# Third weights scaled one step later, moments taken behind the maxima, in a gated cross-attention and mixture-of-experts kernel

## The chip, the cores and the metric
The kernel runs on one core of a Trainium2 chip. The metric is the device time of one execution in microseconds. Five engines work from queues of their own: TensorE (PE, its weight loads PEld), VectorE (DVE), ScalarE (ACT), GpSimd (POOL) and SyncE (SP), which only issues transfers.

## The reference
Sixteen sequences of 256 rows and 256 columns go through two gated branches.

The attention is called as `xattn(q=ctx, c=ln(x))` and takes its queries from the second argument:

```python
Q = ln(x) @ wq; K = ctx @ wk; V = ctx @ wv
x = x + tanh(g_xattn) * softmax(Q @ K.T) @ V
xt = ln(x)                                # 4096 rows
w, idx = top_k(xt @ Wg.T, 2)              # 8 experts, 2 for each row
y[e] = (silu(xt @ W1[e].T) * (xt @ W2[e].T)) @ W3[e].T      # 704 hidden
x = x + tanh(g_ffn) * sum over the two experts of w * y
```

## The kernel before
**Two stages.** The first runs 16 steps, n = 0 to 15, one sequence each. The second runs over pairs of 128-row tiles, each pair of one expert, and some single tiles. In the first stage the weights of the eight experts are also prepared: every fp32 weight matrix is split into a high and a low fp16 half, behind a scale by a power of two that comes from the sum of its squares. First and second weights (`w12`) take a step each: W1 of expert e in the even step 2e, W2 in the odd step 2e + 1. The third weights (`w3`) of expert e are prepared in the odd step 2e + 1.

**How w3 is prepared.** The input tile `w3_in` (128 x 1536 fp32, one buffer) is loaded by three transfers on SP's queue (L434 to L438). ScalarE squares it with a sum along each row (squares3, L689 to L693), TensorE sums over the partitions with a matmul against ones (weight_sum3, L875 to L879), VectorE makes the exponent and the scale (scales, L1057, L1059), ScalarE writes the high half (high3, L678), VectorE the low half, input times scale minus high half (lo3, L1084). The next load waits for lo3. `w12` goes the same way with two buffers: squares L686, scales, hi12 L722, lo12 L1077.

**The order.** Every engine's instructions are written out by hand, and an engine does them in that order; semaphores join the engines. In a step n:
- SP loads x of n + 4, the context of n + 2, w12 of n + 2 (which waits for lo12(n)) and, in an odd step, w3 of the next expert (which waits for lo3 of the same step).
- TensorE: z = the context's product with wq wk^T (L821), values' projection, the transposes of the probabilities of n - 1, weight_sum(n), scores(n), weight_sum3 in an odd step, rank, values(n - 1), the transposes of x of n + 1 (L814).
- ScalarE: copies of z, v and the turned probabilities out of PSUM, squares3 in an odd step, the issue of a finished sequence's store, hi12(n), the exponents of n (L672), the copy of x turned (L727), high3 in an odd step, squares(n + 1).
- VectorE: first_moments(n + 2) (layer norm 1: L1103, L1108), second_moments of an earlier sequence (layer norm 2: L1180, L1184), the scale of w12, maxima(n) (L1157 to L1161, which needs the scores and GpSimd's rstd), slots (L1142 to L1151), the scale of w3 in an odd step, choose (top two experts, L1192 to L1216), residual(n - 1) (L1165, L1171), lo12(n), lo3 in an odd step. Step 14 also plans the first pairs (full_pairs, L1241 to L1264).
- GpSimd: deviations (var_eps L550, L551, rstd L553) for the maxima of n + 1, low_rows (normed rows of layer norm 2 as two fp16 halves: L583 to L592), scatter (four indirect transfers to the rows' places by expert, L573).

`AT_STEP` says at which step a sequence is routed (2, 3, 5, 6, 8, 9, 11, 12, 14 and 15 for sequences 0 to 9). The second stage starts when the rows of sequences 0 to 7 are scattered; in it, TensorE's products to the hidden layer are L949, to the output L981. Its first matmuls need ScalarE's copy of the gathered rows (copy_turned, L699), which stands behind high3 of the last expert in ScalarE's queue.

Of the kernel before, what the change touches and what calls it, by code (L numbers as in the profile page):

```python
# [23 lines left out]
def gated_cross_attention_and_experts(nc, x, ctxT, g_xattn, g_ffn, wqT, wkT, wv, WgT, W1T, W2T, W3T, out):  # L24
# [15 lines left out]
    B, S, D = x.shape  # L40
# [32 lines left out]
    AT_STEP = {2: 0, 3: 1, 5: 2, 6: 3, 8: 4, 9: 5, 11: 6, 12: 7, 14: 8, 15: 9}  # L73
# [23 lines left out]
    with ExitStack() as ctx:  # L97
# [284 lines left out]
        def live(m):  # L382
            return 0 <= m < B
# [27 lines left out]
        @block.sync  # L411
        def _(sp):
            def load_x(m):

                if m >= RING:
                    sp.wait_ge(s_xn2, m - RING + 1)
                    sp.wait_ge(s_x2st[m % 2], 16 * ((m - RING) // 2 + 1))
                sp.dma_start(xa[:, x_at(m):x_at(m) + KT, 0:D], x_v[m]).then_inc(s_x[m % RING], 16)

            def load_ctx(m):  # L420

                at_least(sp, s_v, m - 1)
                sp.dma_start(ctx_s[:, m % 2], ctx_v[m]).then_inc(s_ctx[m % 2], 16)

            def load_w12(m):

                at_least(sp, s_lo12, m - 1)
                if m % 2 == 0:
                    sp.dma_start(w12_in[:, 0], W1_v[:, :, m // 2, :]).then_inc(s_w12[0], 16)
                else:  # L430
                    sp.dma_start(w12_in[:, 1, :, 0:HL], W2_v[:, :, m // 2, HM:H]).then_inc(s_w12[1], 16)
                    sp.dma_start(w12_in[:, 1, :, HL:H], W2_v[:, :, m // 2, 0:HM]).then_inc(s_w12[1], 16)

            def load_w3(e):  # L434
                at_least(sp, s_lo3, e)
                sp.dma_start(w3_in[:, 0:KF, :], W3_v[:, :, e, :]).then_inc(s_w3, 16)
                for half in range(2):
                    sp.dma_start(w3_in[half * HL:(half + 1) * HL, KF, :], W3_w[:, e, :]).then_inc(s_w3, 16)  # L438

            sp.dma_start(wq_t, wqT.rearrange("(c p) d -> p c d", p=P)).then_inc(s_wq, 16)  # L440
            sp.dma_start(wk_t, wkT.rearrange("(c p) d -> p c d", p=P)).then_inc(s_wk, 16)
            sp.dma_start(wg_s[:], WgT.rearrange("(c p) e -> p c e", p=P)).then_inc(s_wg_in, 16)
            load_ctx(0)
            load_x(0)
            sp.dma_start(wv_s[:, :, 0:D], wv.rearrange("(c p) d -> p c d", p=P)).then_inc(s_w, 16)
            load_w12(0)
            load_x(1)
            load_ctx(1)
            load_w12(1)
            load_w3(0)  # L450
            load_x(2)

            sp.wait_ge(s_const, CONSTS)
            sp.dma_start(out[T:T + P, :], zrow[:, 0:D]).then_inc(s_dummy, 16)

            load_x(3)

            for m in range(B):
                if live(m + 4):
                    load_x(m + 4)  # L460
                if live(m + 2):
                    load_ctx(m + 2)
                    load_w12(m + 2)
                if m % 2 == 1 and live(m + 1):
                    load_w3((m + 1) // 2)


            sp.wait_ge(s_map, 1)
            for k in range(2):
                sp.wait_ge(s_scat[k], 16 * KT * TOP_K * ((COUNTED + 1 - k) // 2))  # L470
                sp.wait_ge(s_x2st[k], 16 * 4)

            pad_at = [sp.alloc_register(f"pad_at_{e}") for e in range(E)]

            def pads():

                sp.wait_ge(s_pad_at, 1)
                sp.load(pad_at, pad_i[0:1, :])
                for e in range(E):
                    at = sp.snap(pad_at[e], min_val=e * REGION, max_val=e * REGION + T)  # L480
                    sp.dma_start(xs[bass.ds(at, P), :], zrow[:]).then_inc(s_pad, 16)

            def all_rows():

                for k in range(2):
                    sp.wait_ge(s_scat[k], 16 * KT * TOP_K * (B // 2))
                sp.wait_ge(s_pad, 16 * E)
                sp.wait_ge(s_map, 2)

            def moe_step(i, j, k4, u, on):  # L490
                k = k4 % 2
                if i == -1:
                    sp.wait_ge(s_xn2, 9)
                    sp.wait_ge(s_x2st[0], 16 * 5)
                if i == EARLY - 2:
                    pads()
                    all_rows()
                if on(i + 2):

                    at_least(sp, s_id, i + 1)  # L500
                    for h, (t, _, _) in enumerate(tiles(i + 2, (k4 + 2) % 4)):
                        at = sp.value_load(row_i[0:1, bass.ds(t, 1)], min_val=0, max_val=E * REGION - P)
                        sp.dma_start(xg[:, k, h, :], xs[bass.ds(at, P), :]).then_inc(s_row[k], 16)
            over_slots(sp, moe_step)
            for k in range(2):
                sp.wait_ge(s_add[k], 16 * ((MOE_TILES + 1 - k) // 2))
# [127 lines left out]
        def _(act):  # L634
# [66 lines left out]
            for n in range(-1, B):  # L701
                k, e = n % 2, n // 2
                if live(n):
                    act.wait_ge(s_z, n + 1)
                    act.activation(z_s[:, :, 0:S], z_ps, ACT.Copy).then_inc(s_z_copied, 1)
                    if n == 0:
                        act.wait_ge(s_wvg, 1)
                        act.activation(wv_s[:, :, D:D + E], wvg_ps, ACT.Copy).then_inc(s_wvg_copied, 1)
                        squares(0)
                        gates_of_branches()  # L710
                    act.wait_ge(s_v, n + 1)
                    act.activation(v_s[:, k], v_ps, ACT.Copy, scale=tanh_g[:, 0:1]).then_inc(s_v_copied, 1)
                if live(n - 1):
                    copy_probs(n - 1)
                if live(n) and k == 1:
                    squares3(e)
                if live(n - 2):
                    store_rows(n - 2)
                if live(n):

                    act.wait_ge(s_scale, n + 1)
                    act.activation(w12[0][:, :, n * H:(n + 1) * H], w12_in[:, k], ACT.Copy,  # L722
                                   scale=w_scale[:, 0:1].bitcast(F32)).then_inc(s_hi12, 1)
                    exponents(n)
                if live(n + 1):
                    act.wait_ge(s_t1, n + 2)
                    act.activation(x_t, t1_ps, ACT.Copy).then_inc(s_t1_copied, 1)  # L727
                if live(n) and k == 1:
                    high3(e)
                if n == B - 1:  # L730
                    copy_turned(0, 0)
                if n >= 0 and live(n + 1):
                    squares(n + 1)
# [64 lines left out]
        def _(pe):  # L798
# [41 lines left out]
            def values(m):  # L840
                pe.wait_ge(s_pt_copied, m + 1)
                pe.wait_ge(s_v_copied, m + 1)
                at_least(pe, s_x2, m)
                product(o_ps, probs_t, v_s[:, m % 2], tiles=(0,))

                pe.wait_ge(s_half, min(m + 2, B))
                if m == B - 1:
                    pe.wait_ge(s_place, IN_STEPS)
                if m + 1 == COUNT_STEP:
                    pe.wait_ge(s_plan, 1)  # L850
                product(o_ps, probs_t, v_s[:, m % 2], tiles=(1,)).then_inc(s_pv, 1)
# [42 lines left out]
            for n in range(B):  # L894
                k = n % 2
# [28 lines left out]
                at_least(pe, s_exp, n)  # L924
                at_least(pe, s_xw, n)
                product(sc_and_xw_ps, x_t, z_s).then_inc(s_sc, 1)
                if k == 1:
                    weight_sum3(n // 2)
                if n - 1 in AT_STEP:
                    pe.wait_ge(s_v_copied, n + 1)  # L930
                    rank(AT_STEP[n - 1])
# [120 lines left out]
        def _(dve):  # L1052
# [264 lines left out]
            for n in range(-2, B):  # L1317
                k, e = n % 2, n // 2
                if n == -1:
                    centre_router()  # L1320
                    dve.wait_ge(s_wvt, 1)
                    dve.tensor_copy(wv_t, wvt_ps).then_inc(s_wvt_copied, 1)
                if live(n + 2):
                    first_moments(n + 2)
                if n + 1 in AT_STEP and AT_STEP[n + 1] < n - 1:
                    second_moments(AT_STEP[n + 1])
                if live(n):

                    dve.wait_ge(s_ssq, n + 1)
# [5 lines left out]
                    maxima(n)  # L1335
                if n - 1 in AT_STEP:
                    slots(AT_STEP[n - 1])
                if live(n) and k == 1:
                    dve.wait_ge(s_ssq3, e + 1)
                    scales(halves[:, 2:3, e], ssq3_ps, w_scale[:, 1:2], s_half3, s_scale3, e)  # L1340
# [8 lines left out]
                if n == COUNT_STEP + 1:  # L1349
                    full_pairs()  # L1350
                if live(n) and n < B - 1:
                    lo12(n)
                    if k == 1:
                        lo3(e)
            units()
            second_moments(IN_STEPS)

# [114 lines left out]
```

## Time and profile before

| | us |
|---|---|
| median of 3 runs | 587.07 (585.71 to 587.38) |
| the profiled execution, its own time | 586.03 |
| its span, first to last instruction | 584.3 |
| TensorE busy in the span | 560.0 (96%) |
| VectorE, ScalarE, GpSimd busy | 314.8, 312.4, 290.0 |
| mean granted TensorE clock | 0.991 |

A group of rows says L and a line of the program below, the engine, the operation, the output and the input tiles. `w_in` stands for both `w12_in` and `w3_in`, `w_hi` and `w_lo` for the halves of all weights, `arena` for whatever is carved out of one large tile. A matmul of fp32 operands is one instruction in the trace. In brackets stands how long the engine was idle before the instruction, and who released it. A queue's name with q (SPq) is its transfers or its waits.

### The profile page before, as it was taken

Reading aid. Unit: us, or ns where it says so; the run is one execution under the profiler, and the core shown is the slowest. Engines: PE = TensorE matmul, PEld = TensorE weight load, DVE = VectorE, ACT = ScalarE, POOL = GpSimd, SP = SyncE. Lnnn points to the kernel's source line nnn. Section 1 sums busy time; section 2 is a strip of 40 time slices with the busy share of each in tenths; the row PEclk is TensorE's granted clock in tenths of the full one; section 3 lists DMA queues with packets and bytes.
Section 4 is the critical chain, followed back from the end, with each engine's and each line's share of the span. In section 5 each row is a group of like instructions: output and inputs, shape, how many; then the busy total and the mean of one; then the engine's idle time right before and its main releaser. Section 6 shows DMA issues by size and latency. Waiting matters only on the chain.

```text
span 584.3 us, 14520 instructions
## 1 busy us (share of the span) xinstructions
PE 560.0 (96%) x4641; PEld 487.6 (83%) x4641; DVE 314.8 (54%) x876; ACT 312.4 (53%) x438; POOL 290.0 (50%) x262
## 2 busy tenths in 40 slices
PE   7899998999799999999999999999999999999995
PEld 6687787888678898889889888998988898897883
DVE  3489887988888866833433433343343334333332
ACT  1787887788845554444453544445354444534441
POOL 3039898989878666633333243233324323333323
PEclk8999999999989999999999999999999999999998
DMA  7656888686524444543233322323332242322322
GB/s 232 203 169 184 282 247 267 212 285 192 173 74 137 82 101 105 147 74 66 38 48 51 54 41 46 67 39 48 50 54 41 47 66 40 47 42 44 55 31 27
DMA packets 52371, 61.49 MB, mean 105 GB/s; under 512 B 7632, under 2 KB 46160, under 8 KB 52304
## 3 DMA queue, kind: packets, MB, share of 16 engines
q1 hardware_dynamic: 34368, 38.15, 22.4%
q0 software_dynamic: 13296, 18.23, 18.8%
q10 hardware_dynamic: 4640, 4.20, 2.1%
q8 instruction: 45, 0.74, 0.5%
q14 instruction: 22, 0.18, 0.1%
HBM read 36.90 MB, written 23.66 MB: 104 GB/s over the span
## 4 chain that ended last, share of the span: by engine, by line
PE 69%; POOL 16%; issue 4%; DVE 4%; SPq 2%; DMA 2%; ACT 2%; POOLq 0%; DVEq 0%; ACTq 0%
PE psum L949 38%; PE psum L981 23%; POOL rows_by_expert L573 6%; PE psum L958 4%; POOL arena L583 4%; PE psum L865 3%; POOL rstd L553 2%; POOL xn2r L592 2%; DMA xa<-in_x 1%; POOL var_eps L550 1%; POOL xn2r L589 1%; POOL var_eps L551 1%; PE psum L967 1%; SPq L438 0%; DMA rows_by_expert<-xn2r,slot_i 0%
## 5 line engine op out<-in xcount | busy, mean ns | idle before, releaser
L615 POOL DMA_INDIRECT out<-w_in,id_s x71 | 129.6, 1825 | 235.4 <-ACT w_in L768 116.7
L949 PE MATMUL psum<-arena,w_hi 128*128 128x256 f16 x1408 | 212.4, 274 | 2.6 <-ACT arena L699 1.4
L949 PEld LDWEIGHTS psum<-arena,w_hi 128*128 x1408 | 137.8, 98 | 19.9 <-issue 3.4
L949 PE MATMUL psum<-arena,w_lo 128*128 128x256 f16 x704 | 135.1, 274 | 0.0
L699 ACT ACTIVATE arena<-psum 128x1024 f16<-128x1024 f16 (+1 forms) x39 | 36.9, 947 | 101.3 <-PE psum L865 101.2
L1386 DVE SCALAR_TENSOR_TENSOR arena<-psum,h_unit,arena 128x1280 f32<-128x1280 f32 x32 | 49.6, 1550 | 63.5 <-PE psum L949 63.5
L573 POOL DMA_INDIRECT rows_by_expert<-xn2r,slot_i x64 | 71.5, 1118 | 17.9 <-issue 17.3
L949 PEld LDWEIGHTS psum<-arena,w_lo 128*128 x704 | 69.2, 98 | 8.3
L821 PE MATMUL psum<-arena 128*128 128x264 f32 x256 | 64.5, 397 | 2.5 <-DVE halves L1057 2.2
L744 ACT ACTIVATE arena<-psum,w_unscale 64x256 f32<-64x256 f32 x32 | 14.9, 467 | 87.6 <-PE psum L949 87.6
L981 PE MATMUL psum<-w_hi,arena 128*128 x396 | 59.1, 273 | 1.0 <-ACT arena L758 1.0
L1380 DVE SCALAR_TENSOR_TENSOR arena<-psum,h_unit,arena 64x256 f32<-64x256 f32 x32 | 15.7, 491 | 77.8 <-ACT arena L746 77.6
L981 PE MATMUL psum<-w_hi,w_in 128*128 x385 | 57.3, 273 | 0.0
L821 PEld LDWEIGHTS psum<-arena 128*128 128x128 f32 x256 | 46.1, 190 | 10.4 <-DVE halves L1057 3.5
L746 ACT ACTIVATE arena<-psum,w_unscale 128x1280 f32<-128x1280 f32 x32 | 42.5, 1327 | 0.4
L981 PEld LDWEIGHTS psum<-w_hi,arena 128*128 128x128 f16 x396 | 37.9, 98 | 5.7 <-issue 1.2
L768 ACT ACTIVATE w_in<-psum,wsum 128x256 f32<-128x256 f32 x71 | 33.1, 466 | 14.4 <-PE psum L981 14.4
L981 PEld LDWEIGHTS psum<-w_hi,w_in 128*128 128x128 f16 x385 | 36.8, 98 | 4.1
L981 PE MATMUL psum<-w_lo,arena 128*128 x216 | 33.5, 272 | 0.0
L722 ACT ACTIVATE w_hi<-w_in,w_scale 128x1408 f16<-128x1408 f32 x16 | 23.5, 1469 | 17.2 <-DVE w_scale L1059 17.2
L981 PE MATMUL psum<-w_lo,w_in 128*128 x210 | 32.5, 273 | 0.0
L821 PE MATMUL psum<-arena,qk 128*128 128x256 f32 x128 | 31.5, 391 | 0.0
(194 smaller groups left out, 854.2 us busy)
## 6 DMA issues: line engine op xcount, KB each, us to landing
xa<-rows_by_expert SPq DMA_DIRECT2D x71, 136.0 KB, 2.3
w_in<-in_W1T SPq DMA_DIRECT2D x8, 704.0 KB, 5.0
w_in<-in_W2T SPq DMA_DIRECT2D x8, 640.0 KB, 5.0
w_in<-in_W3T SPq DMA_DIRECT2D x8, 640.0 KB, 6.1
arena<-in_ctxT SPq DMA_DIRECT2D x16, 256.0 KB, 6.3
xa<-in_x SPq DMA_DIRECT2D x16, 256.0 KB, 6.8
out<-xa ACTq DMA_DIRECT2D x16, 256.0 KB, 4.3
out<-w_in,id_s POOLq DMA_INDIRECT x71, 4.2
```

Source lines behind the costliest of these rows:

```text
L573: pool.indirect_dma_start(out=xs[:, :], out_offset=bass.IndirectOffsetOnAxis(ap=slot_i[:, k, col:col + 1], axis=0), in_=xn2r[:, m % ROWS, ...
L583: ins = pool.tensor_scalar(xn2f[:, t, :], xa[:, x_at(m) + t, 0:D], mv2[:, m % 2, t, 0:1], rstd[:, half_of(m), t:t + 1], ALU.subtract, ALU. ...
L615: pool.indirect_dma_start(out=out[:, :], out_offset=bass.IndirectOffsetOnAxis(ap=id_s[:, t8:t8 + 1], axis=0), in_=y_s[:, t8 % 4, :], in_of ...
L699: act.activation(xg_t[:, k, :, :, 0:n], xt_ps[:, :, :, 0:n], ACT.Copy).then_inc(s_xgt, 1)
L722: act.activation(w12[0][:, :, n * H:(n + 1) * H], w12_in[:, k], ACT.Copy, scale=w_scale[:, 0:1].bitcast(F32)).then_inc(s_hi12, 1)
L746: act.activation(act_g[:, 0:KF * N2], g_ps, ACT.Silu, scale=w_unscale[:, 0, bass.ds(expert[u], 1)].bitcast(F32)).then_inc(s_silu, 1)
L768: act.activation(y_s[:, t8 % 4, :], y_ps[t8 % 2], ACT.Copy, scale=wsum[:, t8:t8 + 1]).then_inc(s_y_copied, 1)
L821: ins = pe.matmul(dst[:, t, :], left[:, c, t * P:(t + 1) * P], right[:, c, :], start=(c == 0), stop=(c == 1))
L949: ins = pe.matmul(flat_ps[:, j * N2:(j + 1) * N2], w12[w_part][:, c, bass.ds(e * (2 * H) + j * P, P)], xg_t[:, k, x_part, c, :], start=(q ...
L958: ins = pe.matmul(dst, xg_t[:, k, x_part, c, 0:P], w12[w_part][:, c, bass.ds(e * (2 * H) + at, n)], start=(q == 0 and c == 0), stop=(q == ...
L981: ins = pe.matmul(y_ps[t8 % 2], hid_p[k4 % 2][:, c * n + h * P:c * n + (h + 1) * P], w3[w_part][:, r, bass.ds(e * D, D)], start=(q == 0), ...
L1386: dve.scalar_tensor_tensor(out=hid[:, 0:KF * N2], in0=u_ps, scalar=h_unit[:, 0, bass.ds(e, 1)].bitcast(F32), in1=act_g[:, 0:KF * N2], op0= ...
```

## The change
It moves instructions; all of them are still done, with the same operands.
- SP: the load of w3 for expert e is issued in the even iteration 2e, between the context of 2e + 2 and w12 of 2e + 2, and waits for lo3(e - 1). Before, it was issued at the end of the odd iteration 2e - 1, with the same wait.
- ScalarE: high3(e - 1) stands in the even step 2e, ahead of the store and hi12. The last one, of expert 7, stays in step 15.
- TensorE: weight_sum3 stands between the two halves of values(n - 1) in the odd step, no more ahead of rank and values.
- VectorE: first_moments and second_moments stand behind the scale of w12, maxima and slots. lo3(e - 1) stands in the even step 2e, ahead of lo12(2e); that of expert 7 stays in the second stage.

squares3(e), the scale of w3 and everything else keep their places.

```diff
@@ sync
                 if live(m + 2):
                     load_ctx(m + 2)
+                if m % 2 == 0 and m > 0:
+                    load_w3(m // 2)
+                if live(m + 2):
                     load_w12(m + 2)
-                if m % 2 == 1 and live(m + 1):
-                    load_w3((m + 1) // 2)
@@ scalar
                 if live(n) and k == 1:
                     squares3(e)
+                if live(n - 2) and k == 0:
+                    high3(e - 1)
                 if live(n - 2):
                     store_rows(n - 2)
...
-                if live(n) and k == 1:
+                if n == B - 1:
                     high3(e)
@@ tensor, values(m)
                 product(o_ps, probs_t, v_s[:, m % 2], tiles=(0,))
-
+                if m % 2 == 0:
+                    weight_sum3(m // 2)
                 pe.wait_ge(s_half, min(m + 2, B))
@@ tensor, the step
                 product(sc_and_xw_ps, x_t, z_s).then_inc(s_sc, 1)
-                if k == 1:
-                    weight_sum3(n // 2)
@@ vector
-                if live(n + 2):
-                    first_moments(n + 2)
-                if n + 1 in AT_STEP and AT_STEP[n + 1] < n - 1:
-                    second_moments(AT_STEP[n + 1])
                 if live(n):
                     dve.wait_ge(s_ssq, n + 1)
...
                 if n - 1 in AT_STEP:
                     slots(AT_STEP[n - 1])
+                if live(n + 2):
+                    first_moments(n + 2)
+                if n + 1 in AT_STEP and AT_STEP[n + 1] < n - 1:
+                    second_moments(AT_STEP[n + 1])
                 if live(n) and k == 1:
                     dve.wait_ge(s_ssq3, e + 1)
...
                 if live(n) and n < B - 1:
+                    if live(n - 2) and k == 0:
+                        lo3(e - 1)
                     lo12(n)
-                    if k == 1:
-                        lo3(e)
```

## Rows read from the trace of the kernel before

**Rows 1.** Busy time by stretches: each engine's us (instructions), granted clock, DMA share, GB/s
```profile
40.00:150.00 110.00, 105.59 (x542) 88.19 (x541) 93.95 (x341) 91.25 (x154) 96.91 (x102) 1.00 0.79 244
...
160.70:164.00 3.30, 3.30 (x17) 2.42 (x18) 3.19 (x10) 1.80 (x3) 3.23 (x5) 0.54 0.48 89
```

**Rows 2.** Waits, 40 to 152 us: who for whom, total us, times, longest
```profile
ACT w_hi L722 <- DVE w_scale L1059: 12.5, 8, 3.3
...
DVE mv L1108 <- POOL var_eps L551: 6.7, 3, 2.5
POOL var_eps L550 <- DVE mv L1184: 4.9, 1, 4.9
...
PEld psum L821 <- DVE halves L1057: 3.5, 3, 1.6
...
DVE nbias L1161 <- POOL rstd L553: 1.1, 1, 1.1
```

**Rows 3.** GpSimd: in order of time (start, us), and `xn2f` by line (min/median/max ns)
```profile
42.26 0.70 POOL L550 TENSOR_SCALAR var_eps<-mv 128x2 f32<-128x2 f32 x1 [4.88 <-DVE mv L1184]
...
L583 POOL TENSOR_SCALAR arena<-xa,mv,rstd x16: 1209/1224/3733, 45.0 to 136.4; 128x256 f32<-128x256 f32 x16
```

**Rows 4.** squares3 by line, 40 to 160 us; then steps 9 and 10 in time order
```profile
L693 ACT ACTIVATE w_hi<-w_in x7: 1482/1482/1489, 44.3 to 152.7; 128x1536 bf16<-128x1536 f32 x7
...
99.46 1.48 ACT L693 ACTIVATE w_hi<-w_in 128x1536 bf16<-128x1536 f32 x1
...
101.08 0.30 PEld L879 LDWEIGHTS psum<-ssq,ones_f 128*128 128x128 f32 x2 [0.71 <-ACT w_hi L693]
...
107.93 2.05 PE L821 MATMUL psum<-arena 128*128 128x264 f32 x8
```

**Rows 5.** SP's waits, 40 to 152 us; transfers to 160 us: count, KB, median to landing
```profile
SPq L436 <- DVE w_lo L1084: 4.9, 6, 0.8
...
w_in<-in_W1T SPq DMA_DIRECT2D x8, 704.0 KB, 5.0
...
w_in<-in_W3T SPq DMA_DIRECT2D x8, 640.0 KB, 6.1
...
w_in<-in_W3T SPq DMA_DIRECT2D x16, 64.0 KB, 6.6
w_in<-in_W2T SPq DMA_DIRECT2D x8, 64.0 KB, 2.1
```

**Rows 6.** VectorE in steps 6, 8, 10, 14 in time order; lo3 by line
```profile
73.72 0.69 DVE L1157 TENSOR_REDUCE nmax<-psum 128x2 f32<-128x512 f32 x1 [0.25 <-PE psum L821]
...
77.95 1.88 DVE L1077 SCALAR_TENSOR_TENSOR w_lo<-w_in,w_scale,w_hi 128x704 f16<-128x704 f32 x2
...
92.12 0.75 DVE L1180 BATCH_NORM_STATS2 stats<-xa 128x6 f32<-128x256 f32 x2
...
93.06 0.13 DVE L1057 TENSOR_SCALAR halves<-psum 128x1 int32<-128x1 int32 x1
...
93.29 0.68 DVE L1157 TENSOR_REDUCE nmax<-psum 128x2 f32<-128x512 f32 x1
...
96.63 1.81 DVE L1077 SCALAR_TENSOR_TENSOR w_lo<-w_in,w_scale,w_hi 128x704 f16<-128x704 f32 x2
...
111.50 0.68 DVE L1157 TENSOR_REDUCE nmax<-psum 128x2 f32<-128x512 f32 x1
...
113.88 1.85 DVE L1077 SCALAR_TENSOR_TENSOR w_lo<-w_in,w_scale,w_hi 128x704 f16<-128x704 f32 x2
...
145.89 0.69 DVE L1157 TENSOR_REDUCE nmax<-psum 128x2 f32<-128x512 f32 x1 [0.86 <-PE psum L821]
...
153.21 1.81 DVE L1077 SCALAR_TENSOR_TENSOR w_lo<-w_in,w_scale,w_hi 128x704 f16<-128x704 f32 x2
...
L1084 DVE SCALAR_TENSOR_TENSOR w_lo<-w_in,w_scale,w_hi x6: 1809/1812/1814, 52.6 to 142.0; 128x1536 f16<-128x1536 f32 x6
```

**Rows 7.** From step 15 to the second stage, in time order
```profile
155.32 1.47 ACT L722 ACTIVATE w_hi<-w_in,w_scale 128x1408 f16<-128x1408 f32 x1 [1.01 <-DVE w_scale L1059]
...
158.78 0.61 PE L865 MATMUL psum<-ident,xa 128*128 128x128 f16 x8 [2.07 <-DMA xa<-rows_by_expert]
...
160.70 0.83 PE L949 MATMUL psum<-arena,w_hi 128*128 128x256 f16 x4 [0.87 <-ACT arena L699]
```

## The prediction
> **What bounds the kernel now.** I read the busy time by stretches first [rows 1]. From 40 to 150 us, the attention steps, TensorE, VectorE, ScalarE and GpSimd are busy 105.6, 94.0, 91.3 and 96.9 us of 110: nobody is free by much. Second, the waits of the same stretch [rows 2]: GpSimd waits for VectorE's moments once, 4.9 us for those of tile 1, and then for nobody's again. The others wait for it or for one another: ScalarE 12.5 us for the scale of the first weights, VectorE 6.7 us for GpSimd's `var_eps`. So from 42.26 us [rows 3] GpSimd's queue sets the pace of a step, and is itself lengthened by VectorE: one `xn2f` instruction takes 1.21 us at best and 3.73 us when it meets the subtraction of the low halves. Third, ScalarE's squares of the third weights, once per odd step [rows 4]: 44.3 us in step 3, 152.7 us in step 15, so a pair of steps lasts (152.7 - 44.3) / 6 = 18.1 us. After step 15 the experts' stage is TensorE's alone and the change does not enter it, except through its start.
>
> **What the change does to the load.** This is the part that decides. `w3_in` has one buffer. Before, lo3(e) ends an odd step and its load has the whole even step to land; SP waited at most 0.8 us for it and nobody waited for the data [rows 5]. After, lo3(e-1) ends the even step 2e, the load of set e can only be issued then, and squares3(e) stands early in ScalarE's step 2e+1, ahead of hi12 and the exponents of that step. In the trace lo12(8) starts at 96.63 and takes 1.81, so VectorE is through step 8 at 98.4, and squares3 starts at 99.46 [rows 4, 6]. The cover shrinks from a step to about 1 us. It happens seven times, e = 1 to 7.
>
> How long from the end of lo3 to the data? SP issues 640 KB and two pieces of 64 KB, the last about 1.0 us after the first. Medians from issue to landing are 6.1 and 6.6 us, but there 704 KB of w12 stand directly ahead; 704 KB that stand ahead of others land in 5.0 [rows 5]. After the change w3 is ahead and w12 comes behind it in the queue, so the nearest row is 5.0, and I take 5.1. Bounds: 2.1 us (a 64 KB piece) and 1.0 + 6.6 = 7.6.
> The Trainium skill (DMA: Bandwidth & Descriptors, Anatomy of one DMA) gives about 2.0 us plus the bytes over 436 GB/s, which would be 3.8 us for 768 KB and the sum 7 x 1.3 = 9 us lower; the medians of rows 5 are all longer than that rule, so I keep to them.
>
> **The loop that results.** Count from S, the start of squares3 in an odd step, to the next S.
> - The sum of squares in TensorE stands at S + 1.62 (99.46 to 101.08) [rows 4]. From there to the scores of the even step it was 107.93 - 101.08 = 6.85. Half of values() now comes ahead of that sum: 4 of 8 matmuls, which by the 2.05 us of eight are 1.0. 1.62 + 5.9 = 7.5. ScalarE's own way there loses high3, a pass over as many elements as squares3 (1.48) [rows 4], and doesn't decide.
> - Scores, 2.05 for eight matmuls, until VectorE's `nmax`: 9.6.
> - VectorE from `nmax` to its subtraction, from both ends in the trace [rows 6]: 4.2 us in step 6 (slots, choose, residual), 3.3 in step 8 (choose, residual), 2.4 in step 10 (slots, residual), 7.3 in step 14 with `full_pairs`, of which 1.1 was a wait for GpSimd [rows 2]. Steps 4 and 12 have the contents of steps 10 and 6. The moved moments now stand here: before, they lay in the shadow of the scores. Each set costs 0.94 (92.12 to 93.06): one in steps 6, 12, 14, two in 4, 8, 10. In all 4.3 + 5.2 + 5.2 + 4.3 + 5.2 + 7.1 = 31.3 for the six even steps.
> - lo3 1.8 (1812 ns), the landing 5.1.
> Six loops: 6 x (9.6 + 1.8 + 5.1) + 31.3 = 130.3 us, against 108.4 now: +21.9.
>
> **The clock.** TensorE stands in front of the third sum with half of values() done until S + 1.6; by the loop it gets there some 5 us earlier. A stop of 2.07 and one of 0.87 us at the end of step 15 were followed by 3.3 us at a mean granted clock of 0.54, almost all at 1.2 GHz [rows 1, 7]. In 3.3 us at half speed 1.7 us of work is lost, and the work behind the sum is exactly the path above (transposes, keys, values, scores). I take 1.7 per loop: 6 x 1.7 = +10.2. Bounds: 0, since the many shorter waits (1.6 us at most) of rows 2 left the clock at 1.00 over 110 us, and 3.4 if twice as long a stretch is slow.
> The Trainium skill (TensorE: Matmul & The Clock Gate, Part 1) says that for modelling the ramp's penalty is below 1% of a typical kernel's span; by that at most 5.8 us, and the sum would be 4 us lower. A stop that recurs every other step isn't that typical case, and the trace before has no row of a recurring one.
>
> **The first and the last loop.** The first late load is of set 1. Moments of tile 1 are there at 42.2 [rows 3]. After: 0.5 earlier since TensorE does not stop before the third sum in step 1 (0.71 in step 9) [rows 4], 0.94 later for the first moments that now stand ahead, then lo3 1.8 and the load 5.1: S of step 3 at 49.5, +5.2 over 44.3. Behind S of step 15 the gathered rows are copied after squares3, hi12, exponents, high3. That took 160.70 - 152.7 = 8.0; 1.0 of it was a wait for the scale [rows 7], gone as the scale is made during the load: -1.0. The row load itself (2.07 us of TensorE's wait) is covered then, since GpSimd and SP are long through.
> High3 in the even step costs nothing more: it lies beside the scores, and ScalarE then stands idle ahead of the next squares3; without that cover it would be one pass, 1.5 us a loop. GpSimd gets its moments later by 1.9 us a step, but has 23 instead of 18 us for two steps: it waits, and does not decide. lo3 no longer follows lo12 in one run, so the lock between VectorE and GpSimd may be shorter; worth nothing while GpSimd isn't the bound.
>
> **Sum.** 5.2 + 21.9 + 10.2 - 1.0 = +36.3 on the profiled execution's 586.03 (span 584.3 and 1.7 around it): 622.3. Its time is 1.0 below the median of the runs shown, 587.07; since my addends are read a little long at joints I round down, 621.
>
> **Rivals.**
> (a) The load is exposed, the clock stays at 2.4 GHz, as it did in all of 40 to 150 us: 621 - 10.2 = 611. Against it: no stop there was over 1.6 us.
> (b) The load is longer: 768 KB in 1 KB rows with the store and the scatters beside it, as in the 6.1 and 6.6 of rows 5. At 6.6 it is 7 x 1.5 more: 631.
> (c) The other side: GpSimd stays the bound. Place: its queue from 42 to 152 us. If the data is there when ScalarE comes, the step keeps GpSimd's pace, the waits of rows 2 vanish without effect, and splitting lo3 from lo12 frees two `xn2f` pairs that met both in a run, about 2.5 us each (3.73 against 1.21): 586 - 5 = 581. It decides from the point where a loop of 130.3 / 6 = 21.7 falls below 18.1, that is with a landing of 5.1 - 3.6 = 1.5 us, and that is below the shortest piece's 2.1.
> (d) VectorE's moments, moved behind the maxima, are the new wait while the load costs little (landing in about 2.1): 6 x (21.7 - 3.0 - 18.1) = 3.6 in the loops and 5.2 - 3.0 = 2.2 in the first: 592.
>
> **Chances.** Forecast 621: 0.56. (a) 0.18, (b) 0.18, (c) with a gain 0.03, (d) 0.03, within 0.3% (a run of such luck that the terms cancel) 0.02. A difference under 0.3% can't be told from none here. Slower 0.95, same 0.02, faster 0.03. The range goes to (a) less another half us on each load at the low end (611 - 4 = 607) and to (b) at the high end, 632. The mass beyond it is (c), (d) and the slowest of (b) with a longer slow clock.
>
> **What would show it.** ScalarE idle before squares3 in each odd step from 3 on, 4 to 6 us, released by the DMA of w3_in, some 35 us in all; starts of squares3 some 23 us apart; SP's wait for lo3 long. Granted clock below 1.00 in the slices of the attention stage. GpSimd waits for moments again. TensorE's weight_sum3 wait of about 5 us. Unchanged: the slope of the experts' stage. I would be wrong if squares3 starts without a wait for the DMA; if the clock holds, only the second term falls. Waits for the scale (12.5 us) and of VectorE for `var_eps` should be gone in any case.

## The result and the profile after

| | before | after |
|---|---|---|
| median of 5 runs each, same chip | 587.07 us (585.63 to 587.96) | 621.04 us (620.31 to 625.2) |
| ratio, 95% interval | | 1.0587 [1.0559, 1.0614] |
| profiled execution (its span) | 586.03 (584.3) | 625.2 (623.5) |
| mean granted clock | 0.991 | 0.956 |

The change costs 34.0 us by the medians and 39.2 by the two profiled executions. The profiled execution of the kernel after happens to be the longest of its five; the terms below are measured in it, so they add up to 39, not to 34. The other four, at 620.3 to 622.0 us, have a slightly higher mean clock (0.959 to 0.962); they have no trace, so which terms were smaller in them stays open.

First the busy time by stretches after (columns as in [rows 1]).

```profile
40.00:150.00 110.00, 86.32 (x383) 71.59 (x382) 71.47 (x257) 66.58 (x110) 79.40 (x90) 0.84 0.59 191
40.00:190.00 150.00, 118.81 (x544) 98.68 (x542) 99.10 (x354) 91.13 (x150) 103.75 (x114) 0.87 0.55 176
```

In the 110 us in which TensorE was busy for 105.6 before, it is busy for 86.3, and the others lost 17 to 25 us each; the DMA share fell from 0.79 to 0.59. So no engine has more to do: something is waited for. The granted clock fell from 1.00 to 0.84. Which wait it is, the list of waits says (40 to 200 us: who for whom, total us, times, longest).

```profile
ACT w_hi L694 <- DMA w_in<-in_W3T: 40.1, 7, 8.6
PEld psum L883 <- ACT w_hi L694: 38.8, 7, 8.4
PE psum L883 <- ACT w_hi L694: 35.9, 7, 7.9
DVE halves L1059 <- PE psum L883: 20.9, 7, 4.3
DVE halves L1059 <- PE psum L877: 16.6, 6, 3.3
POOL var_eps L551 <- issue: 15.6, 5, 6.0
POOL var_eps L551 <- ACT arena L673: 15.3, 3, 8.1
...
POOL var_eps L551 <- DVE mv L1186: 7.0, 1, 7.0
```

This is a chain: squares3 (L694) waits for the load of w3, TensorE's sum (L883) for squares3, VectorE's scale (L1059) for the sum. ScalarE's 12.5 us for the scale of w12 and VectorE's 6.7 for `var_eps` [rows 2] have no row any more. GpSimd, which by the prediction's reading set the pace before, now waits for some 38 us in this stretch (the three `var_eps` rows).

SP's waits in the same stretch, and the transfers of w3 and W1 from 30 to 200 us (columns as in [rows 5]):

```profile
SPq L436 <- DVE w_lo L1086: 64.3, 7, 14.1
SPq L431 <- DVE w_lo L1079: 57.8, 6, 11.1
```

```profile
w_in<-in_W3T SPq DMA_DIRECT2D x7, 640.0 KB, 4.6
w_in<-in_W1T SPq DMA_DIRECT2D x6, 704.0 KB, 6.9
...
w_in<-in_W3T SPq DMA_DIRECT2D x14, 64.0 KB, 4.5
```

SP waited 4.9 us in all for lo3 before and waits 64.3 now. w3 itself lands faster than before (4.6 for 6.1) because nothing stands ahead of it, and W1, now behind it, slower (6.9 for 5.0); its cover holds, no engine waits for it.

One loop in order of time, steps 8 and 9 to the load of the next set (start us, length, engine and line):

```profile
111.16 1.81 DVE L1086 SCALAR_TENSOR_TENSOR w_lo<-w_in,w_scale,w_hi 128x1536 f16<-128x1536 f32 x1
...
113.00 0.37 SPq L436 DMA_DIRECT2D w_in<-in_W3T  x1
113.41 1.17 SPq L438 DMA_DIRECT2D w_in<-in_W3T  x2
...
118.12 1.48 ACT L694 ACTIVATE w_hi<-w_in 128x1536 bf16<-128x1536 f32 x1 [5.24 <-DMA w_in<-in_W3T]
...
119.75 0.58 PE L883 MATMUL psum<-ssq,ones_f 128*128 128x1 f32 x2 [4.63 <-ACT w_hi L694]
120.20 2.11 PE L824 MATMUL psum<-arena 128*128 128x264 f32 x4
...
122.95 2.78 PE L824 MATMUL psum<-arena,qk 128*128 128x256 f32 x8
...
127.92 2.03 PE L824 MATMUL psum<-arena 128*128 128x264 f32 x8
...
129.99 0.69 DVE L1159 TENSOR_REDUCE nmax<-psum 128x2 f32<-128x512 f32 x1 [1.54 <-PE psum L824]
...
132.14 1.89 PE L824 MATMUL psum<-arena,qk 128*128 128x256 f32 x8
...
134.16 1.81 DVE L1086 SCALAR_TENSOR_TENSOR w_lo<-w_in,w_scale,w_hi 128x1536 f16<-128x1536 f32 x1
135.33 1.59 POOL L574 DMA_INDIRECT rows_by_expert<-xn2r,slot_i  x1 [0.20 <-issue]
...
136.00 0.37 SPq L436 DMA_DIRECT2D w_in<-in_W3T  x1
136.41 1.45 SPq L438 DMA_DIRECT2D w_in<-in_W3T  x2
137.22 1.30 POOL L574 DMA_INDIRECT rows_by_expert<-xn2r,slot_i  x1 [0.30 <-issue]
```

The reader can walk round it: lo3 at 111.16, the load issued at 113.00, its data at 118.12, the scores at 127.92, `nmax` at 129.99, and lo3 again at 134.16. Each link is released by the one ahead, and no link of this chain overlaps another. Behind the sum TensorE is slow: the half of values takes 2.11 us for four matmuls (four of the same shape took 1.14 at 113.99, before the stop) and the product with `qk` 2.78 for eight; the same eight take 1.89 one step later. The granted clock in 40 slices of the span, in tenths of full speed, shows it as teeth:

```profile
PEclk9997797797995999999999999999999999999998
```

### The profile page after: what moved, and what is told of

The parts are those of the page before. It is cut to its first block, busy times and chain, and to the rows that moved or that the text cites. A ratio compares the mean times of both kernels' runs of the same rounds, so it can differ in the third digit from the quotient of the medians.

```text
span 623.5 us, 14520 instructions
## 1 busy us (share of the span) xinstructions
PE 573.0 (92%) x4641; PEld 499.1 (80%) x4641; DVE 315.2 (51%) x876; ACT 313.0 (50%) x438; POOL 283.7 (46%) x262
## 4 chain that ended last, share of the span: by engine, by line
PE 78%; DVE 9%; DMA 6%; issue 3%; ACT 1%; SPq 1%; ACTq 0%; POOLq 0%; DVEq 0%
PE psum L951 36%; PE psum L983 21%; PE psum L824 11%; DMA w_in<-in_W3T 5%; PE psum L960 4%; PE psum L869 2%; DVE w_lo L1086 2%; PE psum L817 2%; DMA wv_s<-in_wv 1%; DVE xa L1173 1%; PE psum L969 1%; DVE stats L1182 1%; SPq L438 1%; PE psum L883 1%; DVE stats L1105 0%
## 5 line engine op out<-in xcount | busy, mean ns | idle before, releaser
L574 POOL DMA_INDIRECT rows_by_expert<-xn2r,slot_i x64 | 69.1, 1080 | 21.8 <-issue 17.3
L824 PE MATMUL psum<-arena 128*128 128x264 f32 x256 | 70.4, 424 | 0.0
L824 PEld LDWEIGHTS psum<-arena 128*128 128x128 f32 x256 | 49.2, 204 | 7.1
L771 ACT ACTIVATE w_in<-psum,wsum 128x256 f32<-128x256 f32 x71 | 33.1, 466 | 14.4 <-PE psum L983 14.4
L883 PE MATMUL psum<-ssq,ones_f 128*128 128x1 f32 x16 | 4.2, 330 | 35.9 <-ACT w_hi L694 35.9
L824 PE MATMUL psum<-arena,qk 128*128 128x256 f32 x128 | 36.5, 437 | 0.0
L883 PEld LDWEIGHTS psum<-ssq,ones_f 128*128 128x128 f32 x16 | 3.7, 279 | 38.9 <-ACT w_hi L694 38.8
```

The costliest lines, as they stand in the source:

```text
L574: pool.indirect_dma_start(out=xs[:, :], out_offset=bass.IndirectOffsetOnAxis(ap=slot_i[:, k, col:col + 1], axis=0), in_=xn2r[:, m % ROWS, ...
L771: act.activation(y_s[:, t8 % 4, :], y_ps[t8 % 2], ACT.Copy, scale=wsum[:, t8:t8 + 1]).then_inc(s_y_copied, 1)
L824: ins = pe.matmul(dst[:, t, :], left[:, c, t * P:(t + 1) * P], right[:, c, :], start=(c == 0), stop=(c == 1))
```

## The experiments

Ratios are against the kernel before, on the same chip, with 95% intervals. Diffs are to the kernel named. My theory: the third weights' load stands bare on a loop, and the clock falls behind each stop. Its rivals: TensorE's sum or the moments in their new places cost the time, or the clock costs nothing.

**w3_chain_alone** (kernel before, with SP's load, high3 and lo3 moved; moments and sum as before).

```diff
+                if m % 2 == 0 and m > 0:
+                    load_w3(m // 2)
...
+                if live(n - 2) and k == 0:
+                    high3(e - 1)
...
+                    if live(n - 2) and k == 0:
+                        lo3(e - 1)
                     lo12(n)
```


> The kernel before with the third weights' chain moved (load, high3, lo3 in the even step), while the moments and weight_sum3 keep their old places. Theory A (the exposed load costs it all): ScalarE waits some 5.6 us for the DMA of w3_in ahead of each of seven squares3, and the time is close to the changed kernel's, 613 to 622 us: the moments are back in the shadow of the scores (up to 9 sets of 0.94 us off the loop, -8.5), the gain of the first steps is gone (+4). Rival R1 (the moments behind the maxima carry a good part of the loss): under 600 us.

**moments_and_sum** (kernel after, with load, high3 and lo3 put back): the diff above with the signs turned.


> The changed kernel with the third weights' chain put back: the load, high3 and lo3 stand in the odd step as before; moments behind the maxima and weight_sum3 inside values() stay. Theory A: no exposed load, GpSimd's queue sets the pace as before, the first steps gain 2 to 4 us, 580 to 586 us. Rival R1: the moments as a new wait, 592 us or more.

**late_loads_out** (kernel after; it leaves out the loads of sets 1 to 7, and squares3 waits for the first one only).

```diff
             def load_w3(e):
+                if e > 0:
+                    return
```


> The changed kernel, which leaves out the transfers of the third weights of experts 1 to 7 (all are made from expert 0's data), and with them ScalarE's wait for them; every instruction on the engines is the same. Theory A: 578 to 588 us, the whole loss gone, granted clock back at 0.99. Rival R2 (the new order of high3 and lo3 itself, their place ahead of hi12 and lo12 in the even step, costs): 595 us or more.

**filler** (kernel after, with work for TensorE while it would stand).

```diff
                 if m % 2 == 0:
+                    if m > 0:
+                        for _ in range(FILL):                 # FILL = 80
+                            pe.matmul(bank[6][:, 272:400], ones[:], ones[:], start=True, stop=True)
                     weight_sum3(m // 2)
```


> The changed kernel with 80 matmuls of 128 columns (bf16, results unused, into an unused part of a bank) in TensorE's queue ahead of weight_sum3 from the second one on, so that TensorE works while it would wait for ScalarE. ScalarE's wait for the load stays. Theory A with the clock as an own term (about 2.3 us in each of seven loops): 603 to 609 us, mean granted clock above 0.98. Rival R3 (the slow clock lies off the path, the landing alone sets the loop): 619 to 623 us with the clock restored.

Measured:

| run | us | ratio |
|---|---|---|
| w3_chain_alone | 628.08 | 1.0716 [1.0666, 1.0766] |
| moments_and_sum | 583.21 | 0.9929 [0.9905, 0.9954] |
| late_loads_out | 583.65 | 0.9947 [0.9924, 0.9969] |
| filler | 615.58 | 1.0465 [1.0419, 1.0511] |

Without the move of the third weights the rest of the change gains 0.7%; without the late transfers the whole change gains 0.5%, in the profiled execution at a mean clock of 0.999 and with squares3 18.2 us apart (109.0 us for six loops). So all of the loss needs the transfer. These two came as expected. The two others did not.

w3_chain_alone is slower than the whole change, by 7.0 us, where I had expected at most its time. Its waits, 40 to 200 us:

```profile
ACT w_hi L694 <- DMA w_in<-in_W3T: 34.0, 7, 8.9
POOL rows_by_expert L574 <- DVE slot_i L1154: 19.7, 6, 4.5
DVE place L1145 <- PE psum L840: 19.7, 5, 4.7
```

In the kernel after, the third row is absent and the second is down to 4.3 us in two waits. In w3_chain_alone the sum stands ahead of TensorE's rank product (L840) and of all of values. TensorE waits in it for squares3, and the rank and VectorE's `place` wait behind. The long waits of GpSimd's scatters in the second row do not come from the sum alone: in after_sum_old below, where only the sum is back in its old place, they are 5.2 us. That the sum moved was thus not an ornament: with a late load its place is worth time. after_sum_old isolates it.

filler kept the clock up, and still gave back only 5.5 us (621.04 to 615.58), less than expected. Its stretch from 40 to 190 us, beside the 0.87 of the kernel after:

```profile
40.00:190.00 150.00, 140.32 (x1120) 123.64 (x1119) 104.65 (x372) 94.84 (x156) 110.04 (x117) 0.98 0.59 187
```

From squares3 to the scores filler took 7.37 us in four of the six loops (8.04 and 9.05 in the others; at the last of these the filling didn't hold the clock), against 9.80 in the mean of the six after. So a slow clock costs 2.4 us where it is avoided fully, and filler avoided 12.2 of some 14.6 us in six loops. But the loops together fell by 8.0 only, from 148.0 to 140.0. Of the 4.2 us between, 2.9 are longer loads (from issue to squares3 6.1 us in the mean of six, 5.6 after) and 1.4 is a longer way of VectorE from `nmax` to lo3 (33.1 us for 31.7). The first late squares3 also came 1.7 us later than in the kernel after (46.77 for 45.11), for which I have no cause. Two of the loads, in order of time:

```profile
85.25 0.37 SPq L437 DMA_DIRECT2D w_in<-in_W3T  x1
85.66 1.18 SPq L439 DMA_DIRECT2D w_in<-in_W3T  x2
86.36 1.42 POOL L575 DMA_INDIRECT rows_by_expert<-xn2r,slot_i  x1 [0.30 <-issue]
...
92.14 1.48 ACT L695 ACTIVATE w_hi<-w_in 128x1536 bf16<-128x1536 f32 x1 [7.66 <-DMA w_in<-in_W3T]
...
151.87 0.37 SPq L437 DMA_DIRECT2D w_in<-in_W3T  x1
152.28 3.25 SPq L439 DMA_DIRECT2D w_in<-in_W3T  x2
152.98 1.42 POOL L575 DMA_INDIRECT rows_by_expert<-xn2r,slot_i  x1 [0.30 <-issue]
...
159.15 1.48 ACT L695 ACTIVATE w_hi<-w_in 128x1536 bf16<-128x1536 f32 x1 [7.06 <-DMA w_in<-in_W3T]
```

Both have scatters of GpSimd issued right behind the load, and in the second the issue of the two small pieces itself took 3.25 us instead of 1.18. Over the fourteen late loads of this kernel and of the one after, the six with a scatter issued between the load and squares3 took 5.11 to 7.28 us (mean 6.3), the eight without 4.85 to 5.92 (mean 5.3). The fourteen late loads of w3_chain_alone and after_sum_old show the same: 6.0 us in the mean of the six with a scatter, 5.2 of the eight without. But in filler the small pieces' issue also took 2.35 us once with no scatter near, and that load was there in 4.99. No run took the scatters away, so they are a suspect and not shown to be the cause.

**moments_alone** (kernel before; the two moments behind `nmax` and slots in every step).

```diff
-                if live(n + 2):
-                    first_moments(n + 2)
-                if n + 1 in AT_STEP and AT_STEP[n + 1] < n - 1:
-                    second_moments(AT_STEP[n + 1])
...
                     slots(AT_STEP[n - 1])
+                (the same four lines)
```


> The kernel before with the moments behind the maxima and slots, nothing else. Theory A (the 3.8 us of moments_and_sum come from the first steps, where VectorE no longer stands before the statistics of a tile that has not landed while the scale of the first weights is ready): 583 to 585 us. Rival R4 (the gain comes from weight_sum3 inside values()): 586 to 588.

**sum_alone** (kernel before; weight_sum3 between the halves of values).


> The kernel before with weight_sum3 between the halves of values(), nothing else. Theory A: TensorE's 0.3 to 0.7 us ahead of the third sum vanish, but GpSimd's queue sets the pace: 586 to 587 us, no change. Rival R4: 583 to 585.

**moments_first_steps** (kernel before; as moments_alone, but for n <= 1 only).


> The kernel before with the moments behind the maxima in steps -2 to 1 only; from step 2 on they keep their old place. Theory A: the same gain as with all of them moved, 583 to 585 us. Rival R5 (the gain comes from steps 4 to 14, where VectorE waited 6.7 us in all for GpSimd's var_eps): 586 to 588.

Measured: 583.61, 0.9937 [0.9923, 0.9951]; 586.86, 0.9993 [0.9978, 1.0008]; 582.32, 0.9929 [0.9907, 0.9951]. The first two came as expected, the third 0.7 us below its range of 583 to 585. The moments gain 0.6 to 0.7%, and all of that in the first four steps (n = -2 to 1); the sum's place is worth nothing that these runs resolve while the load has a whole step. What the moments gain is seen in VectorE's rows ahead of the first scale, in the kernel before:

```profile
19.92 0.75 DVE L1103 BATCH_NORM_STATS2 stats<-xa 128x6 f32<-128x256 f32 x2 [4.89 <-DMA xa<-in_x]
...
20.87 0.13 DVE L1057 TENSOR_SCALAR halves<-psum 128x1 int32<-128x1 int32 x1
```

and in the kernel after:

```profile
16.01 0.16 DVE L1059 TENSOR_SCALAR halves<-psum 128x1 int32<-128x1 int32 x1 [1.57 <-PE psum L877]
```

Before, VectorE waited 4.89 us for the third tile of x, with the scale of the first weights behind that wait. After, the scale comes first, 4.9 us earlier.

**lo3_head** (moments_and_sum, with lo3(e - 1) early in the even step: right behind the scale, ahead of the maxima; the load in the even iteration, high3 in the odd step as before, since lo3 needs it). The diff is to moments_and_sum, without the load's move.

```diff
                     scales(halves[:, k:k + 1, e], ssq_ps, w_scale[:, 0:1], s_half, s_scale, n)
+                if live(n - 2) and live(n) and k == 0:
+                    lo3(e - 1)
...
                     lo12(n)
-                    if k == 1:
-                        lo3(e)
```


> moments_and_sum with lo3(e-1) at the head of the even step, behind the scale and ahead of the maxima, where VectorE waits for the scores, and the load of w3 behind it; high3 stays in the odd step. The load then has 9 us or more before squares3. Theory A (it is the distance from lo3 to squares3 that decides, not the step lo3 stands in): no wait for the DMA, 579 to 585 us. Rival R2 (lo3 in the even step costs as such): 590 us or more.

**small_late_loads** (kernel after; from set 1 on it leaves out the 640 KB, and keeps the two pieces of 64 KB with their wait; squares3 waits for these alone).

```diff
-                sp.dma_start(w3_in[:, 0:KF, :], W3_v[:, :, e, :]).then_inc(s_w3, 16)
+                if e == 0:
+                    sp.dma_start(w3_in[:, 0:KF, :], W3_v[:, :, e, :]).then_inc(s_w3, 16)
```


> The changed kernel, which leaves out the 640 KB transfer of the third weights from expert 1 on and keeps the two pieces of 64 KB with their wait. Theory A (the loop is as long as the way from lo3 to the data): from the end of lo3 to squares3 about 2.8 us instead of 5.6, seven times, so about 20 us less: 598 to 605 us if each loop still loses the slow clock, down to 590 if the stop is now too short for that. Rival R2 (the order costs, the landing only stands beside it): 612 us or more.

**after_sum_old** (kernel after, with weight_sum3 back ahead of rank and values).


> The changed kernel with weight_sum3 back ahead of rank and values, so that these wait for the late squares3 too. Theory A: the 7 us by which w3_chain_alone was slower than the changed kernel split into some 4 us of the first steps (moments) and some 3 us or more here: 624 to 630 us, with VectorE waiting for rank as in w3_chain_alone. Rival R6 (all of the 7 us are the moments): 620 to 622.

**mix** (lo3_head, with the moments moved for n <= 1 only).


> lo3_head with the moments moved in steps -2 to 1 only. Both of its parts gained alone (lo3_head 581.3, moments in the first steps 582.3). Theory A: 578 to 582 us, since the maxima of later steps are not held up by GpSimd much either way. Rival: 583 or more, the moments ahead of the maxima wait for GpSimd's var_eps again.

Measured:

| run | us | ratio |
|---|---|---|
| lo3_head | 581.32 | 0.9909 [0.9880, 0.9938] |
| small_late_loads | 600.8 | 1.0264 [1.0227, 1.0301] |
| after_sum_old | 627.98 | 1.0717 [1.0686, 1.0748] |
| mix | 581.45 | 0.9908 [0.9881, 0.9934] |

All four came as expected. ScalarE's wait for w3 in lo3_head, then in small_late_loads, then VectorE's for the rank in after_sum_old:

```profile
ACT w_hi L694 <- DMA w_in<-in_W3T: 3.7, 5, 1.1
```
```profile
ACT w_hi L695 <- DMA w_in<-in_W3T: 24.7, 7, 6.6
```
```profile
DVE place L1145 <- PE psum L840: 23.1, 5, 5.1
```

- lo3_head has the load in the same iteration as the changed kernel, yet the wait falls from 40.1 to 3.7 us and squares3 comes every 17.9 us. What decides is not the iteration in which the load stands but what VectorE does ahead of lo3. It is faster than both the kernel before and the kernel after. mix equals it: the moments' order after the first steps is indifferent there.
- small_late_loads gives 20.2 of the 34 us back for fewer bytes alone. ScalarE still waits 3.5 us a time for a load of 128 KB, and the kernel stays 17 us above late_loads_out, which has none. So part of the price goes with the bytes and part stays with even a small transfer on the path. Each part holds its share of the slow clock, which these runs do not split off.
- after_sum_old is where w3_chain_alone is (627.98 and 628.08). It differs from the whole change in the sum's place alone, so that place is worth 7 us by the medians (2.5 by the profiled executions, 627.68 and the long 625.2). In the traces of after_sum_old and w3_chain_alone, which differ in the moments only, squares3 of step 3 starts at 44.36 with them moved and at 50.38 without (-6.0), and the loops from there take 151.9 with and 146.9 without (+5.0). The moments gain at the start about what they cost on the loop.

## Why the prediction held, point by point

The forecast was 621 in a range of 607 to 632; the median is 621.04. That it agrees to the microsecond is luck: the forecast's sum was 622.3, rounded down, the profiled execution took 625.2, and in it single terms are off by up to 4.4 us and partly cancel.

| term | forecast | measured |
|---|---|---|
| S of step 3 against before | +5.2 | +0.8 (45.11 for 44.29) |
| six loops, with the clock | 140.5 | 148.0 (45.11 to 193.09) |
| of that: S to `nmax`, clock included | 11.3 each | 11.87 |
| VectorE, six even steps | 31.3 | 31.7 |
| lo3 to the load's issue | 1.8 each | 1.84 (2.04 in step 14) |
| issue to squares3 | 5.1 each | 5.64 |
| tail, S of step 15 to the second stage | -1.0 | -1.3 (6.7 for 8.0) |
| sum | +36.3 | +39.1 |

The starts of squares3 and its wait, and the tail, in rows of the kernel after:

```profile
L694 ACT ACTIVATE w_hi<-w_in x7: 1482/1482/1483, 45.1 to 193.1; 128x1536 bf16<-128x1536 f32 x7
```
```profile
193.09 1.48 ACT L694 ACTIVATE w_hi<-w_in 128x1536 bf16<-128x1536 f32 x1 [8.56 <-DMA w_in<-in_W3T]
...
198.48 1.01 ACT L700 ACTIVATE arena<-psum 128x1024 f16<-128x1024 f16 x1
...
199.78 1.03 PE L951 MATMUL psum<-arena,w_hi 128*128 128x256 f16 x4 [0.79 <-ACT arena L700]
```

- **The loop** was the step that decides, and it held: 24.66 us in the mean where 23.4 was forecast with the clock, and 18.1 before. I took the landing too short by 0.5 us (it ranged from 4.85 to 7.12). Both bounds of the prediction, 2.1 and 7.6, hold the value; the row I took it from, one transfer of 704 KB, was the right neighbour and a bit optimistic. VectorE's sum is close partly by luck: step 14 took 8.6 us where 7.1 was forecast (its `full_pairs` 4.3 for 2.8), the five others 1.1 less together than forecast.
The Trainium skill (DMA: Bandwidth & Descriptors, Anatomy of one DMA) gives its fit for one transfer issued by GpSimd; worked out for 768 KB it is the prediction's estimate of 3.8 us. This load is three transfers issued by SP in rows of 1 KB, and the shortest of seven took 4.85, so the estimate does not carry over. The prediction's reason, that all medians of rows 5 are longer than the fit, is wrong in one of four: the 64 KB pieces of W2 took 2.1 us, where the fit gives an estimate of 2.15.
- **The clock** was forecast at 1.7 us a loop from one slow stretch at the end of step 15. S to the scores took 9.80 where 7.5 without the clock was forecast, and filler measured 7.37 where the clock held: 2.3 to 2.4. The mechanism is shown, the size was a good quarter short. What filler gains in time is less, 5.5 us by the medians; in its trace longer loads took back 2.9, VectorE 1.4 and the later first loop 1.7.
The Trainium skill (TensorE: Matmul & The Clock Gate, Part 1) puts the ramp's penalty below 1% of a typical span. Here the slow clock took some 14 us of 623 on the path, 2.3%: as the prediction supposed, that sentence does not cover a stop that recurs in every loop.
- **The start** is the step that failed: +5.2 us forecast for squares3 of step 3, +0.8 measured. I counted 0.94 us for moments in front of lo3 and nothing for what moves ahead of them. The row in question, a wait of 4.89 us with the first scale queued behind it, lies before 40 us, where I had not looked; the moments experiments show its worth, some 4 us. The prediction treated a reordering on VectorE as a cost in the loop, but it was a gain at the start as well. The error, -4.4, cancelled most of the errors in the landing (+3.2) and on the way from squares3 to `nmax` (+3.4, the clock).
- **The moved sum** entered the forecast only as half of values (1.0 us a loop). That its old place, with the load late, would hold the rank too (7 us in all by the medians) I had not named; it did not matter to this sum, since the change moves it.
- **Rivals.** (a), a full clock at 611: the granted clock refutes it. (b), a landing of 6.6: the mean was 5.6, not that long. (c), GpSimd still the bound, needs a landing of 1.5, and none was shorter than 4.85; GpSimd waits some 38 us in the list above. lo3_head is what (c) supposed, the data there when ScalarE comes, and its 581 is also what (c) gave, though mostly by another way: squares3 of step 3 starts 4.3 us earlier than before and the six loops take 107.1 us for 108.4, so the gain is the start's, which moments_and_sum has already. (d) needs a landing of about 2.1, and none was shorter than 4.85. No run tests it at that length: the nearest, small_late_loads, has 2.9 to 3.3 us from issue to squares3 and took 600.8, and in late_loads_out the load is off the path altogether, and there (d)'s own sum leaves nothing either (21.7 - 5.1 = 16.6, below 18.1).

## What to carry to other kernels

A buffer with a single copy closes a loop: its last reader, the load, and its first user. Add up that loop from the traces before moving any of the three, and compare it with the pace of the engine that bounds; where the reader is on a queue, the work ahead of it there is part of the loop (lo3 behind the maxima 621, ahead of them 581, with the load in the same place). An in-order engine that waits early drags all that is queued behind it, so look at the first steps too, where waits for the first data are longest, and put what is ready ahead of what waits. Where TensorE stops in every loop, take the time of the work behind the stop from rows at the low clock (here 2.4 us more a loop).

## What I had not expected of the hardware

- Each of the six stops of TensorE in the loops (4.1 to 5.6 us) was followed by a slow stretch: eight matmuls that take 1.89 us took 2.2 to 3.4, and the mean granted clock between 40 and 190 us was 0.87. 80 small matmuls in place of each stop brought it to 0.98.
- The same load, issued the same way with nothing ahead of it in its queue, took between 4.85 and 7.12 us to be there in one execution; with GpSimd's scatters issued behind it, it was 0.8 to 1 us longer in the mean of four kernels' loads. Whether these are the cause stays open, as does why the five runs of the kernel after spread over 4.9 us.
